# Causal mask from TensorE to VectorE in the loop, a rescaling from VectorE to GpSimd

### What does this kernel compute?

```python
q, k, v = (split_heads(layernorm(x) @ W) for W in (Wq, Wk, Wv))       # 16 heads of 16
scores = einsum('bhqd,bhkd->bhqk', q, k)
scores = where(causal, -inf, scores)                                   # k > q
attn = softmax(scores * 256 ** -0.5)
x = x + (attn @ v).reshape(...) @ Wo + bo

gate, y = fp4_linear(x, w_gate), fp4_linear(x, w_up)                   # of layernorm(x)
h = silu(gate) * y                                                     # 704 wide
x = x + fp4_linear(h, w_down)
# fp4: scale = max|block| / 6;  q = nearest grid value of (block / scale);  q * scale
```

### Which lines change?

In the loop (`t` is not a Python integer there) TensorE no longer writes the mask into the bank, and VectorE adds a 128x32 mask, repeated over the heads, while it takes the scores out of the bank into SBUF; the maximum and the subtraction then read SBUF. In the four tiles outside the loop (0, 1, 2 and 15) TensorE still writes the mask. GpSimd multiplies the rounded hidden layer by its block scales for every tile but the last; VectorE did so before for all but the last three tiles, of which GpSimd had two. GpSimd builds the new mask at the start.

```diff
+    def skip(self):
+        self.n += 1
+        self.eng.sem_inc(self.sem, 1)
...
+                        step(nc.gpsimd.memset(causal_mask[:], 0.0))
+                        for g in range(BT):
+                            rows = slice(g * SQ, (g + 1) * SQ)
+                            step(nc.gpsimd.affine_select(out=causal_mask[rows, :], in_=causal_mask[rows, :],
+                                                         compare_op=ALU.is_ge, fill=NEG_HUGE, base=0,
+                                                         pattern=[[-1, SQ]], channel_multiplier=1))
+                        pool.sem_inc(s_clear, 1)
...
+                def rescale_h(t):
+                    pool.wait_ge(s_f_hr, t + 1)
+                    if not (isinstance(t, int) and t == 0):
+                        pool.wait_ge(s_f_ht, t)
+                    nc.gpsimd.tensor_tensor(f_hq[:].rearrange("p (n e) -> p n e", e=QBLK),
+                                            f_hn.rearrange("p (n e) -> p n e", e=QBLK),
+                                            f_scale[:].unsqueeze(2).to_broadcast([P, FB, QBLK]),
+                                            ALU.mult).then_inc(s_f_hq, 1)
...
                     if norm:
                         rescale_x(t - 1)
+                    if gated:
+                        rescale_h(t - 2)
...
                 def scores(t, first=2):
                     score_bank = score_banks(first)
-                    for g in range(RG):
+                    masked_here = isinstance(t, int)
+                    if not masked_here:
+                        pe.wait_ge(s_a_kb, t + 1)
+                        pe.wait_ge(s_a_qc, t + 1)
+                        pe.sem_inc(s_a_begun, 1)
+                    for g in range(RG if masked_here else 0):
...
-                                    start=False, stop=(j == KD - 1), tile_position=(g * RR, b * SQ))
+                                    start=not masked_here, stop=(not masked_here or j == KD - 1),
+                                    tile_position=(g * RR, b * SQ))
...
+                def mask_scores(t, first=2):
+                    a_step.begin(t)
+                    dve.wait_ge(s_a_s, t + 1)
+                    a_step.later(nc.vector.tensor_tensor(
+                        by_group(a_s), a_scores(first),
+                        causal_mask[:].unsqueeze(1).unsqueeze(1).to_broadcast([P, RG, GH, SQ]), ALU.add))
+
+                def take_masked_max():
+                    a_step.sync()
+                    a_step.later(nc.vector.tensor_reduce(a_top, by_group(a_s), AX_X, ALU.max))
...
-                def scale_h(steps):
+                def scale_h(steps, t):
                     steps.sync()
+                    if not (isinstance(t, int) and t == 0):
+                        dve.wait_ge(s_f_hq, t)
...
-                def quantise_h(steps):
-                    rescale(nc, steps, blocks(f_hn), f_scale[:], FB, blocks(f_hq[:]), s_f_hq)
+                def h_rounded(steps):
+                    steps.sync()
                     steps.end()
+                    dve.sem_inc(s_f_hr, 1)
...
                     if attend:
-                        take_max(t)
+                        if masked_here:
+                            mask_scores(t)
+                        else:
+                            take_max(t)
                     if norm:
                         add_attention(t - 1)
                     if attend:
-                        subtract_max()
+                        if masked_here:
+                            take_masked_max()
+                        subtract_max(by_group(a_s) if masked_here else a_scores(2))
...
                     if gated:
                         round_h(f_step, t - 2)
-                        quantise_h(f_step)
+                        h_rounded(f_step)
```

### What does the profiler show before the change?

How to read it: one execution, slowest core, us unless ns; L and a number is a source line. 1 busy time by engine, 2 the same in 40 slices (tenths; PEclk the granted TensorE clock), 3 DMA queues, 4 the chain that set the end, 5 groups by cost and what they waited for, 6 DMA issues and landing times.

```text
span 538.9 us, 19547 instructions
## 1 busy us (share of the span) xinstructions
PE 527.0 (98%) x8266; PEld 429.3 (80%) x8266; DVE 445.3 (83%) x861; ACT 208.5 (39%) x417; POOL 47.9 (9%) x87
## 2 busy tenths in 40 slices
PE   8999999999999999999999999999999999999996
PEld 8778877898878987889877768777777777787775
DVE  3776989898898899888973599889988888889883
ACT  2332323232342323423343655445454444554232
POOL 6001000000000000000200111111111111101120
PEclk9989999999999999999999999999999999999999
DMA  8982330333201221022220000000000000000001
GB/s 290 379 205 82 98 90 12 85 97 90 78 5 73 79 78 65 13 78 78 78 78 4 2 1 13 5 5 10 10 10 10 10 10 10 10 10 10 12 1 33
DMA packets 26094, 31.09 MB, mean 58 GB/s; under 512 B 14672, under 2 KB 22736, under 8 KB 24016
## 3 DMA queue, kind: packets, MB, share of 16 engines
q1 hardware_dynamic: 25680, 30.09, 17.5%
q10 hardware_dynamic: 384, 0.59, 0.4%
HBM read 28.57 MB, written 2.10 MB: 57 GB/s over the span
## 4 chain that ended last, share of the span: by engine, by line
PE 49%; issue 30%; DVE 11%; POOL 3%; ACT 3%; DMA 2%; SPq 1%; POOLq 0%; DVEq 0%; ACTq 0%
PE bank L520 10%; PE bank L545 10%; PE bank L475 9%; PE bank L498 9%; PE bank L536 4%; DMA xwo<-in_L_xattn_w_o_dram 2%; ACT x_oT L670 2%; DVE f_xn L1789 2%; POOL f_rstd L1310 2%; PE bank L1405 1%; DVE f_work L1809 1%; DVE f_amax_x L2022 1%; DVE f_xn L2061 1%; PE bank L509 1%; PE bank L1430 1%
## 5 line engine op out<-in xcount | busy, mean ns | idle before, releaser
L520 PE MATMUL bank<-xwv,x_xcT 128*128 128x512 f32 x128 | 59.6, 609 | 0.9
L498 PEld LDWEIGHTS bank<-x_xcT,xwk 128*128 128x128 f32 x512 | 59.5, 192 | 1.1 <-ACT x_xcT L653 0.3
L475 PE MATMUL bank<-x_xcT,xwq 128*128 128x128 f32 x512 | 59.9, 275 | 0.3 <-DVE xall L816 0.3
L498 PE MATMUL bank<-x_xcT,xwk 128*128 128x128 f32 x512 | 60.1, 275 | 0.0
L475 PEld LDWEIGHTS bank<-x_xcT,xwq 128*128 128x128 f32 x512 | 58.5, 192 | 0.5 <-DVE xall L816 0.5
L545 PE MATMUL bank<-xwo,x_oT 128*128 128x256 f32 x256 | 58.0, 379 | 0.0
L545 PEld LDWEIGHTS bank<-xwo,x_oT 128*128 128x128 f32 x256 | 47.4, 190 | 6.3 <-issue 0.6
L686 ACT COPY x_k_blocks<-bank 64x512 f32<-64x512 f32 x32 | 18.6, 581 | 78.2 <-PE bank L498 78.0
L1405 PE MATMUL bank<-wdT,f_hqT 128*128 128x256 f32 x192 | 45.6, 386 | 0.2 <-ACT f_hqT L1708 0.2
L520 PEld LDWEIGHTS bank<-xwv,x_xcT 128*128 128x128 f32 x128 | 23.4, 193 | 26.4 <-issue 23.6
L1430 PE MATMUL bank<-wuT,f_xqT 128*128 128x192 f32 (+1 forms) x128 | 40.6, 460 | 0.0
(11 more groups left out here) (171 smaller groups left out, 954.8 us busy)
## 6 DMA issues: line engine op xcount, KB each, us to landing
x_ctx_slab<-in_ctx_dram SPq DMA_DIRECT2D x16, 1028.0 KB, 4.8
out_dram<-f_out SPq DMA_DIRECT2D x15, 128.0 KB, 1.7
xall<-in_x_dram SPq DMA_DIRECT2D x1, 1280.0 KB, 13.3
x_first_keys<-in_ctx_dram SPq DMA_DIRECT2D x16, 80.0 KB, 5.4
xwq<-in_L_xattn_w_q_dram SPq DMA_DIRECT2D x1, 1024.0 KB, 7.2
xwv<-in_L_xattn_w_v_dram SPq DMA_DIRECT2D x1, 1024.0 KB, 9.8
xwo<-in_L_xattn_w_o_dram SPq DMA_DIRECT2D x1, 1024.0 KB, 11.9
w_raw<-in_L_ffn_w_down_dram SPq DMA_DIRECT2D x1, 704.0 KB, 8.1
```

Of the source, the lines that this page charges most:

```text
L475: last = nc.tensor.matmul(bank67[:, j // 4, (j % 4) * P:(j % 4 + 1) * P], xwq[:, k, j * P:(j + 1) * P], xcT[:, k, :], start=(k == 0), stop ...
L498: last = nc.tensor.matmul(bank[2 + j // 4][:, (j % 4) * P:(j % 4 + 1) * P], xwk[:, k, j * P:(j + 1) * P], xcT[:, KD + k, :], start=(k == 0 ...
L520: last = nc.tensor.matmul(bank45[:, half, :], xcT[:, KD + k, :], xwv[:, k, half * 512:(half + 1) * 512], start=(k == 0), stop=(k == KD - 1))
```

### What were the times without the change?

| what | value |
|---|---|
| median of 3 runs | 539.9 us (539.79 to 542.21) |
| profiled execution, its own time | 540.65 us |
| its span in the profile | 538.9 us |
| TensorE matmul busy | 527.0 us, 98% |
| VectorE busy | 445.3 us, 83% |
| ScalarE busy | 208.5 us, 39% |
| GpSimd busy | 47.9 us, 9% |
| granted TensorE clock, mean | 0.997 of full speed |
| one loop pass, 408.00 to 422.50 us: TensorE, VectorE, ScalarE, GpSimd busy | 14.50, 12.98, 7.22, 1.87 us |

### Did it help?

Faster: a run takes 0.51% less time than it did.

The changed kernel takes 538.26 us (median of 10 runs, 537.03 to 539.43) against 540.98 us (median of 10, 539.57 to 542.21) of the kernel before, measured side by side: ratio 0.9949, 95% interval 0.9935 to 0.9962, or 2.7 us less (540.98 - 538.26). The profiled execution took 538.41 us, its span is 536.6 us.

What follows compares the result with a forecast made beforehand. The prediction took TensorE to bound the loop, with VectorE nearly full; loop gains of 2.5 to 3.7 us and drain gains of 0.4 to 0.8 us made 3 to 4.5 us, 3.4 taken, for 536.5 us, range 535.2 to 538.9.

Steps and rivals of the forecast that it cites:

- TensorE sets the pace of the loop: Loop over tiles: no gap between TensorE's matmul groups, while VectorE waits 0.86 us per tile for the down product.
- 0.21 to 0.31 us for each of 12 tiles, 2.5 to 3.7 us: Loop: gain from the two bf16 mask matmuls leaving TensorE, 0.31 us between starts, of which 0.1 us may stay.
- The step ahead of the small score tiles: Loop, TensorE before the scores: some 0.1 us of the 0.31 us may be a switch to small tiles that stays.
- VectorE keeps its slack, the shifted scores come when they came: Loop: VectorE gives away 0.89 us of rescaling, adds the mask in about 0.68 us; shifted scores ready as before.
- 0.4 to 0.8 us in the drain: Behind the loop: last tile's maximum no longer follows the rescaling; TensorE's 0.44 us wait included, another 0.4 to 0.8 us gained.
- GpSimd's rescaling, 1.39 us, is off the path: Loop: GpSimd needs 1.39 us for the rescaling; the turned product asks for it some 4 us later.
- The feared mutual slowing: Loop: GpSimd's rescaling and VectorE's mask addition slow each other; with the longer chain, 0.4 us net per tile, about 544 us.
- Nothing for the five operations at the start: Start: five further GpSimd operations priced at nothing, as TensorE has other work queued there.
- the forecast side of 0.5%: Whole kernel: faster by over 0.5% given 0.63, within 0.5% 0.28, slower by over 0.5% 0.09.

### Why was the prediction right?

The main cause of the measured 2.7 us is that the two bf16 mask matmuls left TensorE in the loop's 12 tiles: from the scores of tile 2 to those of tile 15 TensorE took 184.06 us instead of 186.74 us. With these matmuls left out and nothing put in their place (tiles 3 to 14 then go unmasked) the ratio was 0.9950 and a pass 14.28 us (184.08 us over the same stretch); with the mask moved to VectorE and the rescaling left there the ratio was 0.9956 and a pass 14.29 us; with the rescaling moved alone it was 1.0006 and a pass 14.51 us, as in the kernel before.

- *TensorE sets the pace of the loop.* Right. In the loop's passes its work follows without a gap in both kernels, and a pass went from 14.51 to 14.29 us. In the run that moved the rescaling alone, the 0.89 us taken from VectorE turned into idle time, and the pass stayed the same to the hundredth.
- *0.21 to 0.31 us for each of 12 tiles, 2.5 to 3.7 us.* Right at the lower end: 2.68 us from the scores of tile 2 to those of tile 15, 0.22 us a tile. The step ahead of the small score tiles, guessed at 0.1 us, is 0.09 us: 0.31 us from the transposes to the scores where the transposes alone take 0.22, with the mask gone. The Trainium skill (TensorEngine Tiling (Array Packing), Key Properties) says that a change of the tiling mode drains TensorE; the two groups have different tiles, 128 x 128 and 64 x 32, and the trace agrees with 0.09 us, though no run here changed the tile alone.
- *VectorE keeps its slack, the shifted scores come when they came.* Wrong, at no cost. In a pass VectorE works 0.89 us less and 0.69 us more, but in the changed kernel it idles 0.61 us after the rounding, so the subtraction ends 4.35 us after the scores start on TensorE (410.43 + 0.69 - 406.77), where it was 3.63 us (410.56 + 0.68 - 407.61). The wait for the down product, 0.86 us before, is gone. The values start 3.4 us after the transposed exponentials are there, so the loop doesn't feel it. How little was left shows the run with the mask moved and the rescaling kept on VectorE: there it was 13.60 of 14.29 us busy at still the same pass, but in the loop's first pass, which took 14.57 us, TensorE waited 0.18 us for it, and the loop gained 2.32 us instead of 2.68 us. So by these traces 0.36 us of the loop's gain needed GpSimd. A further 0.7 us on VectorE was not tried.
- *0.4 to 0.8 us in the drain.* Just below its lower end: 0.39 us by the trace. With the rescaling moved alone the drain was 0.49 us shorter, with the mask moved alone 0.01 us longer, so it belongs to the rescaling: the last tile's maximum no longer stands behind it, and TensorE's wait of 0.44 us for the transposed exponentials fell away.
- *GpSimd's rescaling, 1.39 us, is off the path.* Right: it ends 3.7 us before TensorE wants it. The feared mutual slowing didn't show: while it ran, the addition of the mask took 0.69 us, and 0.68 us where GpSimd was idle. The Trainium skill (GPSIMD Engine Reference, Key points) has the two contend where VectorE's instruction is in a 2-port performance mode or reads two SBUF inputs. Beside this rescaling VectorE reads one input from a bank or reduces a single one, so the trace doesn't contradict that.
- *Nothing for the five operations at the start, which build the new mask.* Not settled: built but unused, the mask gave a ratio of 1.0003 with an interval of 0.9984 to 1.0021. The changed kernel's trace reached tile 2 0.74 us later than before, but 0.5 us of it was there before GpSimd had begun the mask. Over six traces that moment lies between 307.01 and 309.13 us, latest in a kernel that builds none. In the trace with 307.01, of a kernel that builds the mask, TensorE's granted clock was 1.00 all along; in the other five it fell for some microseconds ahead of tile 2 to 0.50 of full speed, the lower of its two levels (1.2 and 2.4 GHz): in the kernel before at 30 to 34 us and in the changed one at 31 to 35 us, TensorE having been busy without a gap in the microsecond before. So that moment moves by more than the 0.74 us for other reasons than the mask.

The sum taken was 3.4 us, from a stated 3 to 4.5 us. The trace has 2.68 + 0.39 = 3.07 us in loop and drain; the times have 2.7 us with an interval of about 2 to 3.5 us, so their middle lies below the stated sum. Both terms came out at or near their lower ends. In the loop the weight was off: the 0.22 us that the matmuls stream, not the 0.31 us from their start to the next group, was what their leaving gives. In the drain the 0.4 us are about the wait alone, with nothing on top. The forecast time of 536.5 us was 1.8 us low, and 1.1 us of that comes from its base: it subtracted from 539.9 us, a median of three runs, where ten runs beside the changed kernel gave 540.98 us. That the gain fell on the forecast side of 0.5% was luck as much as reckoning: it was 0.51%, with an interval of 0.38 to 0.65%.

### What carries over to other kernels?

Ask first which engine has no gap in a loop pass, and in the loop count only what leaves that engine; work taken from the other one (VectorE) turned to idle time here, even where it was busy for 12.98 of 14.50 us. Price a group of matmuls by the distance between starts, and subtract what the next group would pay behind any neighbour. Before work is handed to a third engine to make room, run without that move: here moving the mask alone brought 2.3 of the 3.1 us that the traces show in loop and drain, and the times (ratios 0.9956 and 0.9949, with overlapping intervals) can't tell the two kernels apart.

### What did the runs show of the hardware that was not expected?

Taking an operation from the end of VectorE's loop body left a gap in its place. With the rescaling as the last operation there is no idle time from the rounding to the next pass's first operation; with a signal to GpSimd as the last step there are 0.61 us. Into tile 15, which follows outside the loop, there are 0.42 us. With the rescaling moved alone the two are 0.49 and 0.32 us, so 0.17 to 0.19 us go with the loop's end in both kernels. That the engine's instruction stream waits for the rounding to end before it signals, and only then takes the loop's end, would explain both, but it is argued and was not tested.

In the drain GpSimd's rescaling of the 256-wide input took 1.14 and 1.15 us instead of 0.62 us in the two kernels' last tile, in the changed one while VectorE rounded 704 elements from two SBUF operands (line L2114, 510.62 to 511.51 us). In a loop pass (417.35 us), where it took 0.62 us, VectorE was reducing a single operand. Timeline of GpSimd, changed kernel:

```profile
501.17 0.62 POOL L1329 TENSOR_TENSOR f_xq<-f_xn,f_scale_x 128x256 f32<-128x256 f32 x1 [3.06 <-DVEq L1847]
506.17 0.55 POOL L1323 TENSOR_TENSOR f_rstd<-f_ve,neg_half 128x1 f32<-128x1 f32 x1 [4.38 <-DVE f_ve L1826]
510.84 1.15 POOL L1329 TENSOR_TENSOR f_xq<-f_xn,f_scale_x 128x256 f32<-128x256 f32 x1 [4.12 <-DVEq L1847]
```

The same section of the Trainium skill (GPSIMD Engine Reference, Key points) names two SBUF inputs on VectorE as a case of contention. The trace agrees: beside such an operation GpSimd took nearly twice as long, though no run here changed that operation alone. The reverse is seen too, in both kernels: VectorE's normalisation of 128x256 took 0.73 us in the loop beside GpSimd's addition of the bias, and 0.41 us in the drain with GpSimd idle.
